# Two graph attention layers: low parts of the node rows one tile later, and a copy moved behind a cast

## What was changed

In layer 0's tile loop VectorE writes the low parts of the node rows of tile t - 3 where it wrote those of tile t - 2, so its loop has three trailing bodies in that layer where it had two. ScalarE casts the first quarter of the adjacency of tile t + 2 ahead of its copy of the turned node tile t - 2, and no longer behind it. Nothing else changes.

```diff
@@ ScalarE, layer_0_tile
                 if T.p4 == PACK - 1 and (T.u is not None or T.k < TILES):
                     store_pair(T)
 
+                if ahead.exists:
+                    cast(ahead, 0)
                 if before.exists:
                     node_copy(1, before)
                 if ahead.exists:
-                    cast(ahead, 0)
                     z_sign(0, ahead, 0)
                     cast(ahead, 1)
                     z_sign(0, ahead, 1)
@@ VectorE, tile
-                    ahead, done, before = T.plus(1), T.plus(-1), T.plus(-2)
-                    done_nodes, before_nodes = l == 0 and done.exists, l == 0 and before.exists
+                    ahead, done, before, earlier = T.plus(1), T.plus(-1), T.plus(-2), T.plus(-3)
+                    done_nodes, before_nodes, earlier_nodes = (l == 0 and of.exists for of in (done, before, earlier))
...
                     if done_nodes:
                         node_stats(1, done)
-                    if before_nodes:
-                        node_low(1, before, 0)
+                    if earlier_nodes:
+                        node_low(1, earlier, 0)
                     if done_nodes:
                         node_mean(1, done)
-                    if before_nodes:
-                        node_low(1, before, 1)
+                    if earlier_nodes:
+                        node_low(1, earlier, 1)
                     if done_nodes:
                         node_centre(1, done)
...
-                sweep(dve, tile, trail=2 - l, step=PACK)
+                sweep(dve, tile, trail=[3, 1][l], step=PACK)
```

## The program it belongs to

```python
def gat(h, adj, W, b, a, b_a):
    Wh = h @ W + b                       # layer 0 uses W.T
    e = leaky_relu((Wh @ a[:128])[:, None] + (Wh @ a[128:])[None, :] + b_a, 0.2)
    return softmax(where(adj > 0, e, -9e15), axis=1) @ Wh

for l in range(2):
    h = maximum(layernorm(x), 0.0)
    x = x + gat(h, adj, W[l], b[l], a[l], b_a[l])
```

## Where the time went without the edit

| | before |
|---|---|
| median of 3 runs | 2162.88 us (2162.27 to 2166.69) |
| profiled execution | 2164.1 us, span 2162.2 us |
| TensorE matmul busy | 1978.1 us (91%) |
| VectorE busy | 1774.1 us (82%) |
| ScalarE busy | 1133.4 us (52%) |
| GpSimd busy | 788.3 us (36%) |
| stretch 300 to 600 us (layer 0): TensorE, VectorE, ScalarE, GpSimd busy | 278.76, 259.46, 228.57, 206.26 us |
| the same stretch: DMA | 78% busy, 291 GB/s |
| stretch 1260 to 1560 us (layer 1): TensorE, VectorE busy | 300.00, 250.45 us |

### Its profile

One profiled execution on the slowest core, in us unless ns is written; L12 is line 12 of the kernel. 1 busy time (PEld: TensorE's weight loads), 2 busy tenths in 40 slices (PEclk: granted clock), 3 DMA queues, 4 the chain that ended last, 5 costly groups with the idle time before them and its releaser, 6 DMA issues.

```text
span 2162.2 us, 46499 instructions
## 1 busy us (share of the span) xinstructions
PE 1978.1 (91%) x16866; PEld 1678.5 (78%) x16866; DVE 1774.1 (82%) x2733; ACT 1133.4 (52%) x1097; POOL 788.3 (36%) x819
## 2 busy tenths in 40 slices
PE   4557999999989999999999699999999999999998
PEld 2336778778777778878778588888888888888887
DVE  4668888888878888888889688888888888888885
ACT  3458778777767777778776332233223332333221
POOL 5654677666667667676765100000000000000000
PEclk9998999999999999999999899999999999999999
DMA  5549778778778778778775900000000000000000
GB/s 190 134 127 336 288 285 312 287 277 308 280 270 312 292 274 301 295 295 312 281 285 211 212 29 30 28 28 29 29 27 12 26 29 29 29 27 29 29 29 9
DMA packets 104788, 357.40 MB, mean 165 GB/s; under 512 B 12336, under 2 KB 61744, under 8 KB 67888
## 3 DMA queue, kind: packets, MB, share of 16 engines
q0 software_dynamic: 36864, 268.45, 32.6%
q1 hardware_dynamic: 65584, 71.73, 11.8%
q10 hardware_dynamic: 2304, 16.78, 2.4%
HBM read 314.84 MB, written 42.07 MB: 165 GB/s over the span
## 4 chain that ended last, share of the span: by engine, by line
PE 46%; issue 21%; DVE 11%; DMA 9%; POOL 5%; ACT 4%; DVEq 1%; POOLq 1%; SPq 0%; ACTq 0%
PE acc L583 45%; DMA adj_sb<-in_adj_dram,adj_index 6%; DVE masks L906 5%; POOL adj_sb L422 3%; ACT sign_a L645 2%; DMA node_rows<-row_parts 2%; ACT sign_z L658 1%; DVE ext L834 1%; DVE part_ac L933 1%; DMA mask_bytes<-pair_a 1%; POOL row_parts L469 1%; DMA masks<-in_x_dram 1%; DVE sign_z L853 1%; DVE centred L767 1%; DVE numer L952 1%
## 5 line engine op out<-in xcount | busy, mean ns | idle before, releaser
L583 PE MATMUL acc<-node_rows,masks 128*128 128x258 f16 x16384 | 1867.1, 274 | 50.4 <-DVE masks L913 21.4
L583 PEld LDWEIGHTS acc<-node_rows,masks 128*128 128x128 fp8e4 x16384 | 1601.9, 98 | 297.0 <-issue 52.3
L658 ACT ACTIVATE sign_z<-t_row,neg_s 128x2048 int8<-128x2048 f32 x256 | 503.0, 1991 | 2.0 <-DVE masks L906 1.9
L645 ACT ACTIVATE sign_a<-adj_sb 128x2048 int8<-128x2048 int32 x256 | 486.3, 1901 | 11.8 <-DMA adj_sb<-in_adj_dram,adj_index 11.6
L422 POOL DMA_INDIRECT adj_sb<-in_adj_dram,adj_index x256 | 443.1, 1731 | 81.1 <-issue 54.4
L664 ACT ACTIVATE part_a<-acc,coef_a 128x258 f32<-128x258 f32 x128 | 60.7, 474 | 685.0 <-PE acc L583 684.9
L853 DVE TENSOR_SCALAR sign_z<-t_row,neg_s 128x2048 int8<-128x2048 f32 x256 | 329.7, 1289 | 2.8 <-issue 2.2
L913 DVE TENSOR_SCALAR masks<-masks 128x2048 uint32<-128x2048 uint32 x256 | 311.8, 1218 | 0.3
L906 DVE STREAM_TRANSPOSE masks<-sign_z 128x2048 uint32<-128x2048 uint32 x128 | 295.0, 2305 | 0.1
L458 POOL TENSOR_TENSOR h_sum<-h_sum,ext 128x128 f32<-128x128 f32 x126 | 112.5, 893 | 315.8 <-DVE ext L834 312.0
L841 DVE SCALAR_TENSOR_TENSOR row_parts<-ext,b_and_d,row_parts 128x129 f16<-128x129 f32 x256 | 91.1, 357 | 149.2 <-POOL row_parts L469 121.1
(11 more groups left out here) (87 smaller groups left out, 691.0 us busy)
## 6 DMA issues: line engine op xcount, KB each, us to landing
node_rows<-row_parts SPq DMA_DIRECT2D x128, 129.0 KB, 7.2
node_rows<-node_rows SPq DMA_DIRECT2D x32, 516.0 KB, 11.8
mask_bytes<-pair_a ACTq DMA_DIRECT2D x16, 1024.0 KB, 5.0
pair_a<-mask_bytes SPq DMA_DIRECT2D x16, 1024.0 KB, 4.8
adj_sb<-in_adj_dram,adj_index POOLq DMA_INDIRECT x256, 8.7
x_old<-in_x_dram SPq DMA_DIRECT2D x64, 64.0 KB, 1.8
x_after_layer<-x_new SPq DMA_DIRECT2D x64, 64.0 KB, 1.5
x_old<-x_after_layer SPq DMA_DIRECT2D x64, 64.0 KB, 1.8
```

What stands on the lines that cost most here:

```text
L583: mm = pe.matmul(acc[T.p][s][:, 0:ROW], stationary[s][:, c // BYTES, c % BYTES, :], node_rows[:, c, ROW * s:ROW * (s + 1)], start=(c == 0) ...
L645: nc.scalar.activation(sign_a[:, T.p, SPAN * r:SPAN * (r + 1)], adj_sb[:, r, :], ACT.Sign, scale=-1.0) \
L658: nc.scalar.activation(sign_z[:, T.p, SPAN * r:SPAN * (r + 1)], t_row[:], ACT.Sign, scale=-1.0, bias=neg_s[:, ds(RGROUPS * T.t + r, 1)]).t ...
```

## Measured

Run time went down by 1.0%.

The kernel with the change takes 2141.27 us (2139.45 to 2142.62, 4 runs), the one before 2162.97 us (2162.27 to 2166.69, 4 runs): a ratio of 0.9896, 95% interval 0.9879 to 0.9913. It is 21.7 us faster, where 50 us were forecast, and 2141.27 us lies above the range of 2094 to 2138 us.

The account below looks back on a forecast made before the run. The prediction took TensorE to bound the first layer's loop once VectorE's wait for GpSimd was gone. From 2163 us it took 60 off for the loop and added 10 for the turn: 2113 us, 8 in 10 between 2094 and 2138.

Parts of the forecast that it names:

- the wait for GpSimd lay on the loop's path: First layer's tile loop: VectorE's 2.01 us a tile (110.8 us) before the second half-row's low part delays centring, signs and masks.
- TensorE then sets the period: First layer's tile loop: VectorE's loop loses about 2.0 us, more than TensorE's 1.11 us lag, so TensorE paces it.
- The loop's gain: First layer's tile loop: 60 us taken as the gain, since adjacency loads must come faster and cost some of 69 us.
- what TensorE could win: First layer's tile loop: TensorE's waits of 1.11 us a tile over 62 tiles, at most 69 us to gain.
- the turn between the layers: Between the layers: row tile 61's store waits for a later low part, holding back reloads by about 10 us, mostly showing.
- the strongest rival: First layer's loop: adjacency loads already set the pace, period stays, late reloads add 10 us, 2173 us; slower given 0.07.

## Looking back

### Why the prediction was right in its direction and wrong in its size

**The main cause.** The change takes VectorE's wait for GpSimd out of layer 0's loop, and that alone makes the kernel faster. But VectorE, no longer late, comes to its next pack, which overwrites the buffer of packed edges, 4.7 us after the store of that buffer was issued, where it came after 8.1 us, and the store lands after 10.1 us, where it landed after 5.0. So in one tile of four VectorE waits 5.4 us for that DMA. It took both: by these figures, as an estimate, the earlier arrival alone would have cost 0.3 us and the later landing alone 2.0 us. With the store issued some 4 us earlier and nothing else changed, the kernel took 2083.44 us and not 2141.27: the new wait took 57.8 us of a possible gain of about 80.

**Right: the wait for GpSimd lay on the loop's path.** VectorE stood 2.0 us a tile in front of the low part of the second half-row, and TensorE waited for what stood behind it. After the change neither wait has a row in the loop, and the first two tiles of each four take 14.65 us, where they took 16.5 and 16.4. Of the two edits this is the one that counts: the later low parts alone took 2137.62 us, the moved copy alone 2163.75 against 2162.49.

**Wrong: "TensorE then sets the period".** This is the step that failed: the forecast took VectorE's loop to be shorter than TensorE's once the wait for GpSimd was gone, and gave no other wait of VectorE a term. It holds for two tiles of four. In the third tile of a group VectorE sets the period, through a buffer that it shares with a DMA. The trace before showed that store landing after 5.0 us, with the pack about 8 us behind its issue, and in one group a landing time of 10.7 us that cost VectorE a wait of 4.1 us. I counted VectorE's loop as 2 us shorter and did not ask which of its waits were empty only because it was late, nor whether the store would still land after 5.0 us once the loop's transfers had shifted. The loop's gain came to 28.6 us, not 60.

**Wrong in size, the other way: what TensorE could win.** The forecast capped the loop's gain at 69 us, from the idle time of TensorE's rows (1.11 us a tile). With no waits left the loop gained 87.3 us (last drain at 1118.27, before at 1205.54). A tile then takes 14.65 us, while a tile of 16.24 us before still showed 15.02 us of busy time. Gaps cost TensorE more than its idle rows count, and the rows show why. The row of one matmul lasts 273 ns, but in the unbroken loop 2684 of them fit in 300 us, so that the next one starts 112 ns later. When a gap stands between them, 0.16 us more is lost than the row gives as idle. In one gap of the trace before:

```profile
792.78 0.49 PE L583 MATMUL acc<-node_rows,masks 128*128 128x258 f16 x3
794.11 0.33 PE L530 MATMUL ps_t<-ident,centred 128*128 128x128 f32 x1 [0.84 <-DVE centred L767]
```

The last of the three matmuls starts at about 793.00, so 1.11 us lie between two starts where 0.11 would do: 1.0 us lost, 0.84 us shown. The waits that the forecast added up were 94 (53, 15 and 26) in some 55 tiles, which makes 0.27 us more a tile: (1.11 + 0.27) x 62 gives an estimate of 86 us, near the 87.3 measured.

**Near in size, wrong in place: the turn between the layers.** 10 us were forecast, because the store of row tile 61 would hold back eleven of the reloads that bring the table of layer 1 on chip. They did start 10.4 us later against the last drain, and the turn grew by 6.8 us, but those reloads are not what sets it: with the low part of tile 61 put back they started 6 us earlier, and the turn stayed at 50.5 us. All reloads from the first to the last take about 45 us in a row, and the first four were held behind the store of row tile 60. With that tile's low part put back too, on top of the early store, the turn took 43.4 us and the kernel 2077.94. The page "DMA: Bandwidth & Descriptors" of the Trainium skill, in its section "Anatomy of one DMA — SWDGE (gpsimd) path", says that a semaphore wait happens on the issuing sequencer and that the DMA engines only consume their queues. The trace agrees: nothing in the program makes the four reloads wait for that row tile, and they go out 1.5 us after its store, behind it in SyncE's program.

**Right: the strongest rival did not come true.** It was that the adjacency loads already set the pace, so that the period would stay. With the store issued earlier the kernel runs the same loads at a DMA share of 0.89, against 0.78 before, in tiles of 14.65 us.

**Open in part: why the store landed later.** Its landing time doubled, from 5.0 to 10.1 us, and with 5.0 us the wait of VectorE would have been well under 1 us. SyncE's transfers are not the likely cause, though its row store and its two transfers of x start within 1.5 us of the store: the last such store of layer 0 after the change has a row store 0.7 us and a load of x 0.2 us ahead of it and no adjacency load beside it, and it landed after 4.8 us. What differs is how much of the adjacency the DMA engines moved until the store landed. q10 is the store and q0 the adjacency loads (packets, MB, share of 16 engines); the first two rows are from before the change (807.29 to 812.3 us), the last two from after it (789.85 to 799.5 us):

```profile
q10 hardware_dynamic: 144, 1.05, 68.4%
q0 software_dynamic: 40, 0.33, 16.0%
...
q0 software_dynamic: 306, 2.24, 61.0%
q10 hardware_dynamic: 144, 1.05, 26.4%
```

One group before the change had 2.63 MB of adjacency moved beside its store, which landed after 10.7 us; with the store issued earlier it was 1.13 MB, and the store landed after 5.9 us. So the adjacency loads that now fall beside the store are the likely cause, but no run moved them alone. "DMA: Bandwidth & Descriptors" of the Trainium skill says under "Issuing engines are not separate DMA queues" that transfers from the scalar, sync and gpsimd engines run on the same 16 DMA engines and interleave; the doubled time of a store with a queue to itself agrees.

### What to carry to other kernels

When a wait on a loop's path goes, list what else the late engine needs, above all buffers that a DMA is still reading, and compare each one's landing time with the engine's new time of arrival: a wait of zero in the profile may only mean that the engine was late. Take the longest landing time that the trace shows (10.7 us here) and not only the median (5.0 us), since the faster loop shifts the transfers that share the DMA engines. Stores that free a buffer belong as early in their issuing engine's program as their data allow, not behind a drain that paces the loop. At the end of a pipelined loop an operation that comes one body later also comes later for what is queued behind it in order; look for the first transfer that is held, not for the largest group.

### What the runs showed of the hardware

TensorE's cost of a gap can be larger than the gap. In the tile that starts at 743.77 after the change, TensorE had waited 3.46 us, and the granted clock of the rows that follow shows half speed, the lower of its two levels (1.2 and 2.4 GHz). The stretches are: ahead of the gap, from the restart on, and later in the same tile (length, busy us of each engine with instructions, granted clock, DMA share, GB/s):

```profile
728.00:732.00 4.00, 4.00 (x39) 3.52 (x37) 3.17 (x4) 2.47 (x3) 3.83 (x2) 1.00 1.01 337
743.77:746.00 2.23, 2.23 (x15) 1.69 (x16) 2.05 (x7) 1.64 (x1) 1.93 (x2) 0.69 0.51 62
746.00:748.00 2.00, 2.00 (x11) 1.49 (x10) 2.00 (x5) 0.62 (x2) 1.78 (x3) 0.50 0.90 348
752.00:756.00 4.00, 4.00 (x38) 3.50 (x36) 4.00 (x7) 3.67 (x5) 2.49 (x3) 1.00 0.97 358
```

The two us at half speed hold 11 matmuls, the four at full speed 38. That tile took 17.20 us. In another group, where TensorE had waited 2.35 us, the clock stayed at 1.00 and the tile took 15.56 us. The length of the wait alone does not tell the two cases apart: after 2.62 us the clock fell in one group, after 3.13 us it stayed in another. So the wait for the store cost more than its own length in some groups: the fourth tile takes 15.5 to 15.8 us in six groups and 16.9 to 17.2 in eight, by an estimate from these times some 12 us of the 57.8.

The second thing is how constant the turn's transfers are: fifteen reloads of 516 KB, a load of edges and the stores of rows between them took 44.6 to 45.3 us from the first reload to the issue of the sixteenth and last in every kernel traced here, with the first one starting anywhere from 5 to 11 us ahead of the drain.
